# Experts' down products in five matmuls instead of six, with the 48-row chunk held twice in the contracted rows

### What is the reference?

```python
def _mlp(x, gw, uw, dw):
    return jax.nn.silu(x @ gw.T) * (x @ uw.T) @ dw.T
...
# H = 256, I_MOE = 176, E = 8, TOP_K = 2, I_SHARED = 352
def expert_body(acc, ws):
    gw, uw, dw, cwe = ws
    y = _mlp(x2d, gw, uw, dw)
    return (acc + cwe[:, None] * y, None)
routed, _ = jax.lax.scan(expert_body, jnp.zeros_like(x2d), (gate_w, up_w, down_w, cw.T))
out = routed.reshape(orig_shape) + _mlp(x, shared_gate_w, shared_up_w, shared_down_w)
...
x = x + 0.5 * _L0_ffn_ref(_layernorm(x, axis=-1), ...)
x = x + _L0_attn_ref(_layernorm(x, axis=-1), ...)
x = x + 0.5 * _L0_ffn_ref(_layernorm(x, axis=-1), ...)
```

### What does the change do?

The second chunk's hidden rows lie twice in a tile's rows: units 128 to 175 at rows 0 to 47 and again at rows 64 to 111. After the transpose ScalarE writes the high part of all 256 columns; VectorE then writes the low part of the first chunk to its own buffer, and the low part of the second copy over the high part at rows 64 to 127. The down weights of that chunk lie at both places too, by more DMAs. One stationary operand then holds the chunk's high and low part, and two matmuls (by the high and by the low weights) do what three did. The product with low hidden rows and low weights comes in as well.

```diff
--- before.py
+++ after.py
@@ -39,6 +39,7 @@
 NS = (TOPK * T + E * (P - 1)) // P
 EG = 2 * I_MOE
 K2 = I_MOE - P
+AGAIN = P // 2
 REGION = T + P
 EMPTY = E * REGION
 HT = TT // 2
@@ -353,7 +355,7 @@
                     r, n, o = r + m, n - m, o + m
             return pieces
 
-        N_EW = [len(expert_runs(e)) + len(down_pieces(e)) for e in range(E)]
+        N_EW = [len(expert_runs(e)) + sum(1 + c for _, _, _, c, _ in down_pieces(e)) for e in range(E)]
 
         def y_uses(f, r, s):
 
@@ -383,7 +385,8 @@
             def load_expert(e):
                 load_gate_up(e, s_ew[e])
                 for b, r, n, c, o in down_pieces(e):
-                    sp.dma_start(draw[o:o + n, e, c, 1, :], w_blocks[r:r + n, SH_BLOCKS + b, GU:WB]).then_inc(s_ew[e], 16)
+                    for at in (o, AGAIN + o)[0:1 + c]:
+                        sp.dma_start(draw[at:at + n, e, c, 1, :], w_blocks[r:r + n, SH_BLOCKS + b, GU:WB]).then_inc(s_ew[e], 16)
 
             def routed(f):
 
@@ -1019,9 +1022,11 @@
                 pe.wait_ge(s_ul, n + 1)
                 if s >= 2:
                     pe.wait_ge(s_y, n - 1)
-                left = [[v[:, s % 2, c * P:(c + 1) * P] for c in range(2)] for v in (uh, ul)]
-                right = [[dnw[:, bass.ds(e, 1), c, w, :].rearrange("p a n -> p (a n)") for c in range(2)] for w in range(2)]
-                product(bank[s % 2][:, 0:H], left, right).then_inc(s_dn, 1)
+                rows = [v[:, s % 2, c * P:(c + 1) * P] for v, c in ((uh, 0), (uh, 0), (ul, 0), (uh, 1), (uh, 1))]
+                for n, (row, c, w) in enumerate(zip(rows, (0, 0, 0, 1, 1), (0, 1, 0, 0, 1))):
+                    i = pe.matmul(bank[s % 2][:, 0:H], row, dnw[:, bass.ds(e, 1), c, w, :].rearrange("p a n -> p (a n)"),
+                                  start=n == 0, stop=n == 4)
+                i.then_inc(s_dn, 1)
 
             def ffn(f):
                 gate_up(f, 2)
@@ -1439,11 +1444,17 @@
                 dve.wait_ge(s_sg, n + 1)
                 if s >= 2:
                     dve.wait_ge(s_t2, n - 1)
-                dve.tensor_tensor(hr[:, s % 2, 0:I_MOE], bank[4 + s % 2][:, I_MOE:EG], sg[:, s % 2, :], ALU.mult).then_inc(s_m, 1)
+                up = bank[4 + s % 2][:, I_MOE:EG]
+                dve.tensor_tensor(hr[:, s % 2, 0:P], up[:, 0:P], sg[:, s % 2, 0:P], ALU.mult)
+                dve.tensor_tensor(hr[:, s % 2, P:H].rearrange("p (a n) -> p a n", a=2)[:, :, 0:K2],
+                                  up[:, P:I_MOE].unsqueeze(1).to_broadcast([P, 2, K2]),
+                                  sg[:, s % 2, P:I_MOE].unsqueeze(1).to_broadcast([P, 2, K2]), ALU.mult).then_inc(s_m, 1)
 
             def hidden_low(f, s):
                 dve.wait_ge(s_uh, NS * f + s + 1)
-                dve.tensor_tensor(ul[:, s % 2, :], bank[6 + s % 2][:, 0:H], uh[:, s % 2, :].bitcast(F32), ALU.subtract).then_inc(s_ul, 1)
+                dve.tensor_tensor(ul[:, s % 2, 0:P], bank[6 + s % 2][:, 0:P], uh[:, s % 2, 0:P].bitcast(F32), ALU.subtract)
+                again = uh[AGAIN:P, s % 2, P:H]
+                dve.tensor_tensor(again, bank[6 + s % 2][AGAIN:P, P:H], again.bitcast(F32), ALU.subtract).then_inc(s_ul, 1)
 
             def combine(f, b):
                 dve.wait_ge(s_yl[b], 16 * (f + 1))
```

### What did one profiled run look like?

One profiled execution on the slowest core, in us unless ns is written; L12 is line 12 of the kernel. 1 busy time (PEld: TensorE's weight loads), 2 busy tenths in 40 slices (PEclk: granted clock), 3 DMA queues, 4 the chain that ended last, 5 costly groups with the idle time before them and its releaser, 6 DMA issues.

```text
span 384.5 us, 7256 instructions
## 1 busy us (share of the span) xinstructions
PE 316.1 (82%) x1902; PEld 264.6 (69%) x1902; DVE 256.1 (67%) x640; ACT 198.5 (52%) x606; POOL 188.3 (49%) x259
## 2 busy tenths in 40 slices
PE   8969916879999968979999988679989487999910
PEld 3657905769998437868788876558669466999910
DVE  4887728455556297578999999784977565554507
ACT  3583802246555012678988876662467023555510
POOL 7357407136666205285666654460177134566630
PEclk9998975599999997988999999898999979999985
DMA  7969433013321421344444432910024331332236
GB/s 233 228 167 325 156 99 81 14 49 110 112 72 56 158 86 34 95 92 102 111 103 111 97 89 69 238 32 2 0 98 159 113 78 43 98 104 71 81 117 251
DMA packets 59880, 41.67 MB, mean 108 GB/s; under 512 B 28731, under 2 KB 54719, under 8 KB 59712
## 3 DMA queue, kind: packets, MB, share of 16 engines
q1 hardware_dynamic: 56096, 32.73, 31.9%
q0 software_dynamic: 3744, 8.47, 5.9%
HBM read 21.14 MB, written 13.60 MB: 90 GB/s over the span
## 4 chain that ended last, share of the span: by engine, by line
PE 40%; DVE 21%; SPq 12%; issue 9%; DMA 8%; ACT 6%; POOL 3%; POOLq 0%; DVEq 0%; ACTq 0%
PE psum L919 26%; ACT prob L831 4%; SPq L386 4%; DMA xg_dram<-padrow 3%; DVE x L1452 3%; SPq L381 3%; DVE nmax L1536 3%; DVE psum L1533 3%; PE psum L987 3%; POOL y_dram L567 2%; PE psum L1014 2%; SPq L392 2%; DMA yab<-y_dram 2%; DVE pall L1578 2%; SPq L393 2%
## 5 line engine op out<-in xcount | busy, mean ns | idle before, releaser
L567 POOL DMA_INDIRECT y_dram<-y,yi x46 | 49.1, 1068 | 54.4 <-ACT y L727 32.6
L628 POOL TENSOR_SCALAR_AFFINE_SELECT pcur<-pall 128x512 fp32r<-128x512 f32 x64 | 41.9, 655 | 36.9 <-ACT pall L848 24.5
L547 POOL DMA_INDIRECT xg_dram<-xa,idx x32 | 34.0, 1061 | 36.0 <-DVE idx L1359 27.1
L831 ACT ACTIVATE prob<-psum,nmax 128x128 f32<-128x128 f32 x128 | 45.2, 365 | 11.8 <-DVE nmax L1536 11.7
L919 PE MATMUL psum<-guh,th 128*128 x92 | 36.5, 397 | 13.0 <-issue 10.9
L1435 DVE TENSOR_TENSOR tl<-psum,th 128x256 fp32r<-128x256 f32 x46 | 19.4, 423 | 31.5 <-ACT th L706 31.5
L919 PE MATMUL psum<-dnw,uh 128*128 x184 | 39.8, 310 | 0.1
L713 ACT ACTIVATE sg<-psum 128x176 f32<-128x176 f32 x46 | 14.6, 318 | 46.4 <-PE psum L919 46.4
L1442 DVE TENSOR_TENSOR hr<-psum,sg 128x176 f32<-128x176 f32 x46 | 15.7, 341 | 32.9 <-ACT sg L713 32.9
L919 PE MATMUL psum<-guh,tl 128*128 x92 | 31.9, 347 | 0.0
L919 PE MATMUL psum<-gul,th 128*128 x92 | 31.9, 347 | 0.0
(11 more groups left out here) (249 smaller groups left out, 936.9 us busy)
## 6 DMA issues: line engine op xcount, KB each, us to landing
xg<-xg_dram SPq DMA_DIRECT2D x46, 130.0 KB, 2.1
yab<-y_dram SPq DMA_DIRECT2D x8, 512.0 KB, 5.0
qring<-qs SPq DMA_DIRECT2D x64, 64.0 KB, 2.0
xg_dram<-padrow SPq DMA_DIRECT2D x17, 130.0 KB, 9.4
graw<-w_blocks SPq DMA_DIRECT2D x8, 256.0 KB, 3.7
kring<-keys SPq DMA_DIRECT2D x14, 128.0 KB, 2.3
wsm<-w_small SPq DMA_DIRECT2D x1, 1216.0 KB, 8.5
sraw<-w_blocks SPq DMA_DIRECT2D x3, 384.0 KB, 6.6
```

The lines of the kernel that those rows point to most:

```text
L547: pool.indirect_dma_start(xg_dram, bass.IndirectOffsetOnAxis(ap=idx[:, a, t:t + 1].bitcast(U32), axis=0), xa[:, t, :], None, bounds_check= ...
L567: pool.indirect_dma_start(y_dram, bass.IndirectOffsetOnAxis(ap=yi[:, s % YR:s % YR + 1].bitcast(U32), axis=0), y[:, s % YR, :], None, boun ...
L628: pool.affine_select(out=pcur[:, s, w, :].rearrange("p (h q) -> p h q", h=QG), in_=pall[:, s, w, :].rearrange("p (h q) -> p h q", h=QG), c ...
L831: i = act.activation(prob[:, s, h * P:(h + 1) * P], bank[2 * s + h // 2][:, lo:lo + P], ACT.Exp, bias=nmax[:, s, h:h + 1], accum_out=psums ...
```

### What were the times without the change?

| | |
|---|---|
| median of 3 runs | 387.75 us (384.71 to 388.52) |
| the profiled execution, its own time | 386.26 us |
| its span | 384.5 us |
| TensorE busy | 316.1 us (82%), 1902 matmuls |
| VectorE busy | 256.1 us (67%), 640 instructions |
| ScalarE busy | 198.5 us (52%), 606 instructions |
| GpSimd busy | 188.3 us (49%), 259 instructions |
| queue of the DMAs issued by engines | 56096 packets, 32.73 MB |

### What did the forecast say?

TensorE was taken to bound the steady tiles, VectorE the first tiles of each pass. Matmul -4.2, VectorE +0.6 and loads +2.5 gave -1.1 us, so 386.6 us, range 383.0 to 390.0 us.

### Faster or slower?

The edit cost 1.7% of the run time.

The change made the kernel slower: 394.42 us (391.33 to 399.42, 6 runs) against 387.04 us (384.71 to 388.94, 6 runs), a ratio of 1.0166 with a 95% interval of 1.0102 to 1.023. The forecast was 386.6 us. The profiled execution took 393.57 us, its span is 391.7 us.

The account below looks back on a forecast made before the run.

Parts of the forecast that it names:

- the removed matmul: Steady tiles of both feed-forward passes: one down matmul less saves 0.12 us in each of 35 tiles, 4.2 us in all.
- The low part as two instructions: First tiles of each pass, bound by VectorE: 0.07 us more for each pair, 0.6 us lost over about nine tiles.
- The chain: First tiles of each pass: VectorE does low hidden rows, then next expert's low weights; the next gate product waits 0.77 us.
- The slack: VectorE in the first tiles of each pass: the multiply that is also split has slack; no cost was given.
- the case against: All 4.7 us of issues exposed, low clock one tile longer in VectorE-bound tiles: about 390.5 us; slower by over 1%: 0.16.
- The loads: Before the first pass's tiles: ten more DMA issues, 384 KB, delay the padding row's store; 2.5 us lost.
- the price by issues: Added loads ahead of the first pass: ten issues at 0.47 us each, 4.7 us.
- that by bytes: Added loads ahead of the first pass: 384 KB at 325 GB/s, 1.2 us.
- TensorE is the limit: Steady part of both passes: TensorE bounds the tile pitch of 2.13 us, so a removed matmul is worth 0.12 us.

### Why was the prediction wrong?

It forecast 386.6 us, and the kernel takes 394.4 us, by the ratio 1.66% (1.02 to 2.3) more than before. The sum was 4.2 us saved by the removed matmul, 0.6 us lost on VectorE and 2.5 us lost by the loads. Main cause: VectorE's added instruction on rows 64 to 127 and the added loads cost more than forecast, and the removed matmul saved next to nothing to set against them. With that one instruction run over all 128 rows (which loses the 48-row chunk's high part and leaves the other work as it is) the loss shrinks from 1.66% to 0.89% (0.36 to 1.42) with the second load and from 1.36% (0.97 to 1.75) to 0.67% (0.24 to 1.09) without it, so about 3 us of the 6.4 us (1.66% of 387) hang on its 64 rows.

**The low part as two instructions, forecast at 0.07 us more a tile, 0.6 us in all.** This term failed most for its size. The chain was read rightly: in the first tiles of a pass the next gate product waits for VectorE. But the price assumed that the second instruction would overlap its neighbours as the others do, and that the multiply, split as well, has slack. A tile of the second pass that VectorE bounds took 3.33 us before and 3.70 us after, both at full clock, 0.37 us more. Of that, 0.14 us is the two splits, as the kernel with the splits alone shows (3.47 us), and 0.23 us is the 64 rows. The split of the low part itself costs 0.04 to 0.06 us, as forecast. The split multiply costs the rest of the 0.14 us: the low part follows it with no idle time at full clock (0.38 us from start to start, 0.28 before). The slack was read at half clock, where the same two starts lie 0.49 us apart with and without the split, and the whole tile takes 5.09 us against 5.03.

The trace shows how the 64 rows cost: an instruction that starts at row 64, and the next ones that go back to row 0, each start after the end of the one before (0.30, 0.32 and 0.93 us from start to start, and 0.19, 0.20 and 0.80 us with 128 rows). The first two of these delays lie ahead of the gate product and add up to the 0.23 us. In the Trainium skill, the page "VectorE: DVE Perf Modes", section "Two Vector instructions with no wait between them", has the rule: an instruction whose operands start in another group of 32 partitions than the last access to the same memory (SBUF, or PSUM, where TensorE writes) is held until all earlier ones have finished. The traces agree in each of the three places. In the first pass the instruction behind the low gate weights touches SBUF alone and overlaps again (0.81 us from 76.03 to 76.84), and the next one that reads PSUM is held once more (76.84 + 0.69, start at 77.55).

**The clock, which stood only in the case against.** In the profiled execution the clock fell once more in the first tiles of each pass, after it had risen. TensorE's windows after the change (busy, granted clock, DMA share, GB/s):

```profile
77.00:82.00 5.00, 2.27 (x15) 1.00 0.13 40
82.00:87.00 5.00, 3.67 (x16) 0.59 0.15 45
87.00:92.00 5.00, 5.00 (x29) 0.73 0.18 58
...
320.00:325.00 5.00, 3.40 (x15) 0.68 0.01 3
325.00:330.00 5.00, 4.08 (x16) 0.64 0.16 52
```

Before, the same view shows full speed from 82 to 87 us and from 320 to 325 us:

```profile
82.00:87.00 5.00, 4.63 (x33) 1.00 0.29 83
...
320.00:325.00 5.00, 3.22 (x24) 1.00 0.17 55
```

At 1.2 GHz a VectorE-bound tile after the change takes 5.33 us in the first pass and 4.73 us in the second, at full clock 4.31 and 3.70 us. By these figures the second fall cost about 1.4 us in the second pass (tiles of 4.08 and 4.73 us) and about as much in the first, where, as an offset, the later start left only two tiles of 5.33 us in the first stretch at 1.2 GHz and not three of 5.03 us. The mean granted clock goes the same way: 0.908 to 0.910 before, 0.913 with the missing matmul alone, 0.911 with the splits alone, 0.899 after the change without the second load, 0.896 after the change, 0.904 with the low instruction on 128 rows. So it is lower where five matmuls and VectorE's longer chain come together, and not with five matmuls alone or the splits alone. What makes it fall stays open. It is not the 64 rows alone: with 128 rows and without the second load it fell once more as well in the profiled execution (1.00 from 77 to 82 us, 0.66 from 82 to 87 us). Nor does TensorE's busy time ahead of it tell the cases apart: it had been busy for 2.27 of 5 us ahead of the fall, but for 2.27 of 5 us too, from 82 to 87 us, in the kernel with 128 rows and the second load, and for 2.40 and 2.80 of 5 us from 72 to 82 us with the splits alone, and there the clock stayed up. How much of the 3 us is the clock and how much the 0.23 us a tile stays open as well: with about eight such tiles the latter alone is 1.8 us. Two filler matmuls in each of the first five tiles of a pass brought 2.2 us in the medians (ratio 1.0114, 1.0064 to 1.0163), not clear of chance.

**The loads, forecast at 2.5 us between 1.2 and 4.7 us.** The mechanism was right, and the size too small. The last store behind them is issued 4.06 us later, and the first tile starts 3.6 us later (62.45 us for its gate product, 58.83 before); over five traces with the added loads and five without, it is 3.4 us. So they came near the price by issues (ten at 0.47 us) and far from that by bytes. In the time, the loads alone gave 1.27% (0.43 to 2.11), but taking them out of the change gave back only 0.3%, and 0.2% with the 128-row instruction. The three agree only at the edges of their intervals; some of the later start may be given back in the tiles, as in the stretch at 1.2 GHz above, and what they cost in the time stays open between 1 and 4 us.

**The removed matmul, forecast at 0.12 us in 35 steady tiles, 4.2 us.** This term missed by most microseconds. With the matmul alone left out of the kernel before, the time was the same (0.9998, 0.9957 to 1.0038). The steady stretches of the changed kernel's trace are 1.9 us shorter, but about 1.4 us of that is three tiles of 2.5 to 2.7 us in the trace before; such tiles come with five matmuls too (2.80 and 2.88 us in the change without the second load). The median steady tile went from 2.15 to 2.14 us in the first pass and from 2.17 to 2.12 us in the second. The five matmuls do take 0.12 us less, but the pitch stayed at 2.14 us, as TensorE's own instruction queue needs that long for a tile: the load of the expert's number into a register, the arithmetic and the addresses occupy it for 0.85 us, and the weight load of the next gate product starts right behind them. With the expert a constant in the changed kernel (so some tiles use another expert's weights) every steady tile took 1.99 to 2.03 us, which is the forecast pitch, and the kernel 387.6 us. GpSimd's scatter, which the chain of waits names after the change, followed to 2.01 us and was no limit. So the step "TensorE is the limit" was right, but it was read as the matmuls, where two limits of TensorE lay within 0.03 us of each other: the queue's 2.14 us, and for six matmuls an estimate of 2.01 + 0.12 = 2.13 us, which no run measured by itself.

**The sum and the case against.** The strongest case against was 390.5 us, with all issues exposed and one more tile at the low clock. (Its terms add up to 388.9 us without that tile, for which 1.6 us are then left, where "above 3 us instead of 2.1 us" makes about 1 us.) Both happened in the profiled execution, and it was still 4 us short: it had the VectorE term at 0.07 us a tile and the full 4.2 us of gain.

What no run explains: with the 128-row instruction and without the second load the kernel is still 0.67% (0.24 to 1.09) slower than before, while the splits alone and the missing matmul alone add up to 0.25%, within the intervals of all three. The clock may be part of it: it fell once more in that kernel's trace, where one tile of the first pass took 3.08 us, and its mean is 0.904.

### What carries over to other kernels?

Before a saved matmul is priced at its duration, look at the engine's own queue in the trace: register loads, address arithmetic and waits between the matmuls set a pitch of their own, and when the matmuls fill the time to within a few hundredths of a microsecond, taking one away gains only those. Before an instruction that starts at another row, here 64, is added to a chain on VectorE, count that it and its followers may start only after the one before has ended: here 0.11 to 0.13 us at each of three starts a tile, two of them on the path that the next tile waits for. Slack that is read while TensorE runs at half its clock need not be there at full clock: here a split that cost nothing at 1.2 GHz cost 0.1 us a tile at 2.4 GHz. Loads issued one by one ahead of a wait are to be priced by issues too, here 0.4 us and more each.

### What did the runs show of the hardware that was not expected?

A VectorE instruction of 128 columns on rows 64 to 127 took as long as one on 128 rows (0.29 and 0.28 us), and removed the overlap at three starts: 0.30 instead of 0.19 us, 0.32 instead of 0.20 us, and 0.93 instead of 0.80 us. On TensorE's queue a register load from SBUF took 0.30 us and it took 0.85 us from its start to the first weight load that uses the value.
